# Second attention's maxima from the high halves alone, two heads as four quadrants of the array

## The edit

Two chunks, the same 128 queries and 400 keys of both heads, are computed together by a new function from the high halves of q and k alone, instead of from high and low half of q. Each head takes 64 rows of the array, and its queries two column tiles of 64. A pair starts once both banks of the pair before are reduced. The order of the chunks becomes head innermost, and the list of chunks for each unit is pairs only. The maxima of the first iteration, which are computed ahead of this loop, stay as they were.

```diff
@@ -90,7 +90,7 @@
 
 def program(nc, a, out):
     L0 = Layer(0, 4, D0 ** -0.5 / KSCALE, [2, 2, 2, 2, 1, 0, 1, 0, 1, 2, 2, 2, 1, 2, 2, 2, 2, 2, 2, 2], 22, 4, 12)
-    L1 = Layer(1, 2, D1 ** -0.5, [2, 2, 1, 1, 1, 1, 1, 2, 2, 2, 1], 11, 3, 8)
+    L1 = Layer(1, 2, D1 ** -0.5, [2, 2, 0, 2, 0, 2, 0, 2, 2, 2, 2], 11, 3, 8)
     LS = (L0, L1)
 
     es = ExitStack()
@@ -265,8 +265,10 @@
             if l == 0 and n == 0:
                 half, pair, ch, i, qt = c // 16, c // 8 % 2, c // 4 % 2, c // 2 % 2, c % 2
                 ch, i = NCH // 2 * half + ch, 2 * pair + i
+            elif (l, n) == (1, 0) or l == 0:
+                i, qt, ch = c // (NT * NCH), c // NCH % NT, c % NCH
             else:
-                i, qt, ch = c // (NT * NCH), c // NCH % NT, c % NCH
+                i, qt, ch = c % 2, c // (2 * NCH), c // 2 % NCH
             return i, qt, ch
 
         def key_head(l, n, i):
@@ -1313,6 +1315,24 @@
                     last = tiled(64 if n else P, o[:, 0:w], QA[:, s, at], KAB[s][:, 0, j, c0:c0 + w], start=True, stop=True)
                 last.then_inc(mx_scored[l], 1)
 
+            def two_heads(n, k):
+
+                _, qt, ch = chunk_of(1, n, 2 * k)
+                c0, w = CHUNKS[ch]
+                s = n % RING
+                pe.wait_ge(mx_reduced[1], L1.chunks * n + 2 * k)
+                if k == 0:
+                    pe.wait_ge(k_dup[s], 32 * (n // RING + 1))
+                    pe.wait_ge(q1_hi, 4 * n + 2)
+                    pe.wait_ge(q1_lo, 2 * n + 2)
+                for at in range(0, P, 64):
+                    for j in range(2):
+                        rows, cols = slice(64 * j, 64 * j + 64), TC * j + P * qt + at
+                        last = mm(MBANK[1][j][at:at + 64, 0:w], QA[rows, s, cols:cols + 64], KAB[s][rows, 0, j, c0:c0 + w],
+                                  start=True, stop=True)
+                        if at:
+                            last.then_inc(mx_scored[1], 1)
+
             def turn_maxima(l, n):
                 pe.wait_ge(m_neg[l], n + 1)
                 if n >= 2:
@@ -1444,7 +1464,10 @@
                         if n and u == L.out_at:
                             output(l, n - 1)
                         for c in L.plan[u] if n + 1 < L.iters else ():
-                            chunk(l, n + 1, c)
+                            if l == 0:
+                                chunk(l, n + 1, c)
+                            elif c % 2 == 0:
+                                two_heads(n + 1, c // 2)
                         if fills(l, n) and u in FSLOTS:
                             step = FSLOTS.index(u)
                             free_fill(n + 2, step)
```

## The program it belongs to

```python
x = x + tanh(g_xattn[0]) * L0_xattn(layernorm(x), ctx)        # 16 heads of 16, with position bias
x = x + tanh(g_ffn[0]) * L0_ffn(layernorm(x))
x = x + tanh(g_xattn[1]) * L1_xattn(layernorm(x), ctx, ctx)   # 16 heads of 64: the change is here
x = x + tanh(g_ffn[1]) * L1_ffn(layernorm(x))                 # 8 experts, 2 used per token

def L1_xattn(query, key, value):                  # 2048 queries, 1601 keys
    q, k, v = heads(query @ w_q), heads(key @ w_k), heads(value @ w_v)
    attn = softmax(einsum('bhqd,bhkd->bhqk', q, k) * 64 ** -0.5)
    return merge(einsum('bhqk,bhkd->bhqd', attn, v)) @ w_o
```

## Baseline

| | |
|---|---|
| time, median of 3 runs | 413.46 us (412.54 to 413.89) |
| the profiled execution's own time | 412.7 us |
| its span, slowest of 8 cores | 410.8 us (406.3 to 410.8 over the cores) |
| TensorE matmul busy | 386.5 us, 94% of the span |
| VectorE busy | 298.8 us, 73% |
| ScalarE busy | 254.0 us, 62% |
| GpSimd busy | 166.5 us, 41% |
| VectorE's maxima of chunks, both attentions (L890) | 256 of them, 133.2 us, 567 ns each |
| chain of work that ended last | TensorE 72%, VectorE 13%, ScalarE 5%, GpSimd 4% |

### Profiler output for the unedited kernel

How to read it: one execution, slowest core, us unless ns; L and a number is a source line. 1 busy time by engine, 2 the same in 40 slices (tenths; PEclk the granted TensorE clock), 3 DMA queues, 4 the chain that set the end, 5 groups by cost and what they waited for, 6 DMA issues and landing times.

```text
span 410.8 us, 14741 instructions; the slowest of 8 cores (406.3 to 410.8 us)
## 1 busy us (share of the span) xinstructions
PE 386.5 (94%) x6436; PEld 296.5 (72%) x6436; DVE 298.8 (73%) x571; ACT 254.0 (62%) x477; POOL 166.5 (41%) x162
## 2 busy tenths in 40 slices
PE   4999898999999999899999999999999998999997
PEld 4577665646454676567898888988889767788886
DVE  5789695898745468978878788797887788547443
ACT  3572877687788346777657677576785673325442
POOL 2250310079940500449764755547566692000000
PEclk9799999999999989999999999999999998999999
DMA  7938132231000103200313102131111600000000
GB/s 191 196 70 180 55 108 102 80 105 57 2 3 3 42 2 86 79 22 0 105 43 104 42 7 100 43 105 42 43 64 42 199 8 2 2 2 2 1 2 27
DMA packets 14705, 24.32 MB, mean 59 GB/s; under 512 B 1275, under 2 KB 9852, under 8 KB 14628
## 3 DMA queue, kind: packets, MB, share of 16 engines
q1 hardware_dynamic: 14225, 23.09, 20.7%
q10 hardware_dynamic: 416, 0.28, 0.2%
HBM read 17.37 MB, written 0.26 MB: 43 GB/s over the span
## 4 chain that ended last, share of the span: by engine, by line
PE 72%; DVE 13%; ACT 5%; POOL 4%; issue 4%; DMA 2%; SPq 0%; POOLq 0%; ACTq 0%; DVEq 0%
PE bank L1155 55%; PE bank L1385 12%; DVE MX L890 7%; POOL ACC L522 4%; ACT PB L650 3%; DMA U<-ctx_t 2%; PE bank L1161 2%; PE bank L1413 1%; DVE U L960 1%; DVE WQ L960 1%; PE bank L1179 1%; PE bank L1540 1%; ACT U L624 1%; ACT R L584 0%; DVE X L936 0%
## 5 line engine op out<-in xcount | busy, mean ns | idle before, releaser
L890 DVE TENSOR_REDUCE MX<-bank 128x1 f32<-128x400 f32 (+1 forms) x256 | 133.2, 567 | 43.0 <-PE bank L1155 42.3
L650 ACT ACTIVATE PB<-bank 128x512 f32<-128x512 f32 (+1 forms) x208 | 120.9, 595 | 45.5 <-PE bank L1155 42.9
L522 POOL TENSOR_TENSOR ACC<-ACC,PB 128x512 f32<-128x512 f32 (+1 forms) x77 | 107.1, 1391 | 59.4 <-DVE ACC L945 32.0
L1155 PE MATMUL bank<-U 109*32 109x128 f16 (+4 forms) x1304 | 73.5, 300 | 4.9 <-ACT PB L650 2.3
L1155 PEld LDWEIGHTS bank<-U 109*32 109x32 f16 x1304 | 34.7, 96 | 32.5 <-ACT PB L650 16.7
L1385 PE MATMUL bank<-PB,U 128*32 128x256 f32 (+2 forms) x520 | 49.5, 380 | 0.9 <-issue 0.6
L1385 PE MATMUL bank<-PB,R 128*64 128x256 f32 (+1 forms) x312 | 42.5, 384 | 0.0
L1155 PE MATMUL bank<-QA,R 128*64 128x256 f16 x312 | 40.6, 276 | 0.8 <-ACT PB L650 0.5
L1155 PE MATMUL bank<-QB,R 128*64 128x256 f16 x312 | 40.7, 276 | 0.0
L1155 PE MATMUL bank<-W1H,CTH 128*64 128x128 f16 (+2 forms) x338 | 37.1, 219 | 0.0
L1155 PE MATMUL bank<-W1L,CTH 128*64 128x128 f16 (+2 forms) x338 | 37.1, 219 | 0.0
(11 more groups left out here) (191 smaller groups left out, 772.7 us busy)
## 6 DMA issues: line engine op xcount, KB each, us to landing
S<-w SPq DMA_DIRECT2D x14, 512.0 KB, 5.3
R<-R SPq DMA_DIRECT2D x12, 200.1 KB, 3.1
U<-W1H SPq DMA_DIRECT2D x6, 200.1 KB, 4.5
U<-ctx_t SPq DMA_DIRECT2D x3, 400.0 KB, 8.5
R<-wk SPq DMA_DIRECT2D x2, 512.0 KB, 4.8
R<-wv SPq DMA_DIRECT2D x2, 512.0 KB, 4.3
WQ<-wq SPq DMA_DIRECT2D x2, 512.0 KB, 3.7
WO<-wo SPq DMA_DIRECT2D x2, 512.0 KB, 4.4
```

What stands on the lines that cost most here:

```text
L522: nc.gpsimd.tensor_tensor(out=ACC[0:kr, n % 2, :], in0=ACC[0:kr, n % 2, :], in1=PB[0:kr, s % PR, :], op=ALU.add).then_inc(p_added, 1)
L650: nc.scalar.activation(PB[0:kr, s % PR, :], SBANK[s % 2][0:kr, :], ACT.Exp, scale=L.scale).then_inc(exp_done[l], 1)
L890: nc.vector.tensor_reduce(MX[:, i, qt, ch:ch + 1], MBANK[l][c % len(MBANK[l])][:, 0:w], axis=AX.X, op=ALU.max).then_inc(mx_reduced[l], 1)
L1155: last = mm(o[at:to], lhs[:, at:to], rhs, **flags)
```

## Measured

Run time went up by 0.82%.

The changed kernel takes 417.16 us (median of four runs) against 413.30 us for the kernel before, timed beside it. One of the four runs had a die at a lower clock; it counts in the median but not in the ratio, which is 1.0082 (95% interval 1.0051 to 1.0113): about 3.4 us slower.

The account below looks back on a forecast made before the run. TensorE was taken to bound the filled iterations: about 4 us lost on pairs, plus 1.5 us of VectorE waits there and 1.5 in the first iteration, 7 at most, taken as 4.5, giving 418 us, range 410.5 to 424.

Parts of the forecast that it names:

- TensorE bounds five of the eight iterations: Second attention's five filled iterations: TensorE is the bound, busy 25.30 us of 25.30 in one window, with VectorE at 20.44.
- Four quadrants stream together: Each pair of chunks in second attention: if all four quadrants stream together, 0.17 us is saved, at eight pairs an iteration.
- A change of shape lets the next matmul start only some 0.07 to 0.08 us before the recorded end of the last one: Before and after each pair on TensorE: a change of tile shape costs about 0.12 us, two cost 0.24.
- Four small weight loads add 0.05 us: At each pair on TensorE: four weight loads that nothing hides cost some 0.05 us more.
- The forecast of 0.11 us lost for each pair: Net on TensorE, a pair takes 0.46 us instead of 0.35; over 8 pairs in 5 filled iterations, about 4 us lost.
- VectorE makes the first pairs of an iteration wait: Filled iterations: late reductions and two expert-weight splits (4.29 us) delay the next iteration's pair; 0.3 us each, 1.5 us altogether.
- The first iteration loses 1.5 us: Second attention's first iteration, TensorE busy 16.94 of 18.50 us and VectorE 15.50: reductions no longer overlap scores, costing 1.5 us.
- terms of 7 us: Whole kernel: TensorE's and VectorE's losses together 7 us at most, taken as 4.5 because each may partly hide in the others.
- the 3 us put on VectorE: VectorE's waits in second attention: 1.5 us over the filled iterations and as much in the first iteration.

## Afterwards

### Why the prediction was right

The main cause of the outcome is that every pair of chunks leaves TensorE's tile shape and comes back to it, which costs more than the pair wins. The matmuls around a pair are tiles of 128 rows by 64 columns, the pair's are 64 by 64. Such a visit to another shape cost 0.24 us when the single chunks of the kernel before were put on 64 rows, and streaming four quadrants together wins 0.17. With the pairs, their order and their waits kept and only the products put back on 128 rows, the kernel took 412.72 us, the time of the kernel before (ratio 0.9983, 0.9964 to 1.0002), and a filled iteration (one that also computes later queries, keys and values) fell from 26.21 to 25.46 us, against 25.30 before the change.

- *TensorE bounds five of the eight iterations, so what a pair costs there counts in full.* Right: these iterations went from 25.30 to 26.21 us, and with only TensorE's products put back 0.75 us of it was gone, 0.09 for each of 8 pairs, where the trace shows 0.10 lost at a pair.
- *Four quadrants stream together, which wins 0.17 us for each pair.* Right: the four matmuls last 0.36 us instead of 0.54.
- *A change of shape lets the next matmul start only some 0.07 to 0.08 us before the recorded end of the last one instead of 0.19, so two cost 0.24 us.* Right in size, with some luck, as it was read from a change of rows from 128 to 1 and back, once in the kernel and among other matmuls: at a pair the next matmul starts 0.07 us before the recorded end, and in the kernel before with its single chunks taken from 64 rows, 11 visits to the other shape in an iteration, each visit cost 0.24 us. The Trainium skill (TensorEngine Tiling (Array Packing), Key Properties) says that changing the tiling mode, not just the tile, drains TensorE. The trace agrees, with 0.10 us lost ahead of a pair and 0.12 behind it.
- *Four small weight loads add 0.05 us.* No run measures this term by itself, and the forecast read it from no row. With two loads and two matmuls for a pair instead of four, 0.15 us of an iteration came back, 0.02 for each pair; but the 0.24 of a visit already holds loads that nothing covers, so the term may in part be counted twice. Together the change of shape and the loads were put at 0.29 us and took 0.26 (the 0.09 lost and the 0.17 won). The forecast of 0.11 us lost for each pair became 0.09, and that of 4 us in five iterations (0.11 x 8 x 5 is 4.4) became 3.75.
- *VectorE makes the first pairs of an iteration wait behind the splits of expert weights, 0.3 us in each filled iteration.* The size was too large and the place was wrong. What was measured is 0.16 us, the rest of the loss with the products back on 128 rows. It comes from unit 2, the third of the 13 tiles of keys in an iteration, where the next keys wait for the split of the queries, which stands behind the two reductions of unit 1. The pair that was expected to wait did not: the splits took 3.79 us in that iteration instead of the 4.29 that the forecast used (4.51 in a filled iteration of the kernel before; what made them shorter is not known), the reductions behind them ended at 247.32, and the pair started at 247.99, its usual 0.10 us after it was due.
- *The first iteration loses 1.5 us, as VectorE can no longer reduce one bank while the other fills.* This step missed: the first two iterations together grew from 41.6 to 42.9 us, and 0.9 of this is the filled one; 0.4 is left for the first. With the pairs and their waits kept and the products back on 128 rows they took 41.8, of which 0.16 is the filled one again, so nearly nothing of the 0.4 comes from the waits. In the trace TensorE does wait there for the reductions of a pair (1.3 us in two waits from 178 to 198 us); since it was idle for 1.56 of 18.50 us in that stretch before, too, the waits seem to take the place of others.

From its first score to the experts second attention lost 4.8 us where the clocks were alike: 193.8 us against 189.0 to 189.1 on cores 0, 1 and 7 of the kernel before. That is 3.75 for the shape and 0.8 for the wait in five filled iterations and 0.4 in the first, less 0.2 behind them. The whole kernel lost only 3.4 us, by the ratio. In the profiled run of the kernel before the other five cores took 190.4 to 190.6 us for second attention, as TensorE's granted clock fell to 0.50 there for a while and cost them 1.4, which fits the difference; how often it fell in the other runs is not on record. So the mechanism was right and the nearness of the number is partly luck: the forecast cut terms of 7 us to 4.5 without a working, of the 3 us put on VectorE about 0.8 came, and the clock, which it did not consider, took off 1.4.

### What to carry to other kernels

In this kernel idle rows of the array were not worth filling, because the products around them had another tile shape: each visit to the other shape and back cost 0.24 us and won 0.17. It would take neighbours of the same shape, or more work of the new shape in one visit, to pay for the way in and out; neither was run. A change of shape that happened once in the trace of before was enough to price it: compare how long before the recorded end of a matmul the next one starts, within a shape (0.19 us) and across shapes (0.07 to 0.08), and whether its weight load starts ahead of it or only with it. And when chunks are moved from one unit to another, look at what the unit that becomes empty had hidden: the keys' wait for the split of the queries was there before, behind a chunk.

### What was not expected of the hardware

The edges on the way in and out are not all of a visit: the eight float32 matmuls that follow a pair directly took 0.92 us to the next start, and 0.86 where no change of shape came before them. With float16 matmuls of 400 columns behind the pair the first two starts were 0.19 us apart (248.29 and 248.48) and the later ones 0.17. So the first matmuls after a change cost 0.02 to 0.06 us more.

Not every change of the rows in use costs. Once in an iteration four float32 matmuls on 65 rows stand between products on 128 rows (in the kernel before at 246.56, between starts at 246.39 and 246.99). They start 0.19 us before the recorded end of the matmul ahead, the next one 0.20 before theirs, as within one shape, and their weight loads run 0.17 ahead. From 128 rows to 64 and back cost 0.24 us.

Four quadrants and two row tiles of the same work differ little at the edges: the recorded length is 0.36 us for four matmuls of 64 by 64 and 0.34 for two of 64 by 128, and the next shape starts 0.29 and 0.27 us after the first.
